# Reordering the steps of a software-pipelined attention stage on all engines

## What was changed

The order of the work within a step is changed on all five engines of the attention phase: where the residuals and probabilities are loaded and stored, when the piece of the next phase's weights is loaded and split (one step earlier), when x of the next pair is measured, normalised and turned (the first transpose goes ahead of the last product of the queries), when scores and weighting take their turns, when the low part of the output of tile 1 is taken (in its own step and not the next), and how the exponentials interleave with the keys and queries. The division of tile 0, e = 1 moves from GpSimd to VectorE. The copy of the values no longer waits for the weighting of the pair before.

```diff
--- before.py
+++ after.py
@@ -1170,19 +1170,20 @@
             def pair_step(n):
                 if is_pair(n - 1):
                     store_probs(n - 1, 0, 1)
+                    load_probs(n - 1, 0, 0)
                 if is_pair(n - 2):
-                    load_residual(n - 2, 1)
                     store(n - 2, 0)
                 if is_pair(n - 1):
                     load_probs(n - 1, 0, 1)
-                    load_probs(n - 1, 0, 0)
                     store_probs(n - 1, 1, 0)
                     store_probs(n - 1, 1, 1)
-                    load_residual(n - 1, 0)
-                    load_probs(n - 1, 1, 0)
-                    load_probs(n - 1, 1, 1)
                 if is_pair(n - 2):
                     store(n - 2, 1)
+                if is_pair(n - 1):
+                    load_probs(n - 1, 1, 0)
+                    load_residual(n - 1, 0)
+                    load_probs(n - 1, 1, 1)
+                    load_residual(n - 1, 1)
                 if is_pair(n):
                     store_probs(n, 0, 0)
 
@@ -1224,10 +1225,10 @@
                 pool.wait_ge(max_done, 2 * (TPP * n + tile) + e + 1)
                 nc.gpsimd.tensor_scalar(negmax[:, heads], smax[:, heads], -scale, 1.0, ALU.mult, ALU.mult).then_inc(negmax_done, 1)
 
-            def divide(n, tile, e):
+            def divide(n, e):
 
                 heads = slice(HALF * e, HALF * (e + 1))
-                pool.wait_ge(inv_done, 2 * (TPP * n + tile) + e + 1)
+                pool.wait_ge(inv_done, 4 * n + 2 + e + 1)
                 half = probs[:, e, :, :, :].rearrange("p c h i -> p h c i")
                 nc.gpsimd.tensor_tensor(half, half, inv[:, heads].unsqueeze(2).unsqueeze(3).to_broadcast([P, HALF, NSQ, SQ]),
                                         ALU.mult).then_inc(pool_divided, 1)
@@ -1249,29 +1250,27 @@
                 if is_turned(n + 1):
                     load_x(n + 1, 1)
                 if is_pair(n - 1):
-                    piece_low(n - 1)
+                    negative_max(n - 1, 1, 1)
                 if is_turned(n + 1):
                     rstd_of(n + 1, 0)
                 if is_pair(n - 1):
-                    negative_max(n - 1, 1, 1)
-                    divide(n - 1, 1, 0)
+                    divide(n - 1, 0)
                 if is_turned(n + 1):
                     rstd_of(n + 1, 1)
                 if is_pair(n - 1):
-                    divide(n - 1, 1, 1)
-                if is_pair(n - 2):
-                    add_bias(n - 2, 1)
-                if is_pair(n):
+                    divide(n - 1, 1)
+                if is_pair(n):
+                    piece_low(n)
                     negative_max(n, 0, 0)
-                    load_piece(n)
-                if is_pair(n - 1):
-                    add_bias(n - 1, 0)
+                if is_pair(n + 1):
+                    load_piece(n + 1)
                 if is_pair(n):
                     negative_max(n, 0, 1)
                 if is_turned(n + 2):
                     load_x(n + 2, 0)
-                if is_pair(n):
-                    divide(n, 0, 1)
+                if is_pair(n - 1):
+                    add_bias(n - 1, 0)
+                    add_bias(n - 1, 1)
 
         @block.tensor
         def _(pe):
@@ -1371,16 +1370,19 @@
                     keys_queries(n, 4)
                     keys_queries(n, 5)
                     keys_queries(n, 6)
+                if is_turned(n + 1):
+                    turn(n + 1, 0)
+                if is_pair(n):
                     keys_queries(n, 7)
                 if is_turned(n + 1):
-                    turn(n + 1, 0)
                     turn(n + 1, 1)
                 if is_pair(n - 2):
                     project(n - 2, 1)
+                if is_pair(n):
+                    scores(n, 0)
                 if is_pair(n - 1):
                     weigh(n - 1, 0)
                 if is_pair(n):
-                    scores(n, 0)
                     values(n, 0)
                     values(n, 1)
                 if is_pair(n - 1):
@@ -1434,8 +1436,6 @@
             def copy_values(n, tile):
 
                 act.wait_ge(v_done, TPP * n + tile + 1)
-                if not is_first(n):
-                    act.wait_ge(out_done, TPP * (n - 1) + tile + 1)
                 nc.scalar.activation(v[:, tile, :], value_bank(tile), ACT.Copy).then_inc(v_ready, 1)
 
             def out_high(n, tile):
@@ -1466,47 +1466,50 @@
                 pass
 
             def pair_step(n):
-                if is_pair(n - 1):
-                    piece_high(n - 1)
-                if is_pair(n):
+                if is_pair(n):
+                    piece_high(n)
                     kq_high(n, 0)
+                if is_pair(n - 1):
+                    exponentials(n - 1, 1, 0, FIRST_HEADS)
+                if is_pair(n):
                     kq_high(n, 1)
-                if is_pair(n - 1):
-                    exponentials(n - 1, 1, 0, FIRST_HEADS)
-                if is_pair(n):
                     kq_high(n, 2)
                 if is_pair(n - 1):
                     exponentials(n - 1, 1, 0, LAST_HEADS)
                 if is_pair(n):
                     kq_high(n, 3)
+                if is_pair(n - 1):
+                    exponentials(n - 1, 1, 1, FIRST_HEADS)
+                if is_pair(n):
                     kq_high(n, 4)
                 if is_pair(n - 1):
-                    exponentials(n - 1, 1, 1, FIRST_HEADS)
                     exponentials(n - 1, 1, 1, LAST_HEADS)
                 if is_pair(n):
                     kq_high(n, 5)
                     kq_high(n, 6)
+                if is_turned(n + 1):
+                    modulate(n + 1, 0)
+                if is_pair(n):
                     kq_high(n, 7)
                 if is_turned(n + 1):
-                    modulate(n + 1, 0)
                     modulate(n + 1, 1)
                 if is_pair(n - 1):
                     out_high(n - 1, 0)
                 if is_pair(n):
                     exponentials(n, 0, 0, FIRST_HEADS)
-                    copy_values(n, 0)
                     exponentials(n, 0, 0, LAST_HEADS)
+                    exponentials(n, 0, 1, FIRST_HEADS)
                 if is_turned(n + 1):
                     x_high(n + 1, 0)
                 if is_pair(n):
-                    exponentials(n, 0, 1, FIRST_HEADS)
                     exponentials(n, 0, 1, LAST_HEADS)
+                    copy_values(n, 0)
                 if is_turned(n + 1):
                     x_high(n + 1, 1)
+                if is_pair(n - 1):
+                    out_high(n - 1, 1)
                 if is_pair(n):
                     copy_values(n, 1)
-                if is_pair(n - 1):
-                    out_high(n - 1, 1)
 
             schedule(act, first, pair_step)
 
@@ -1557,9 +1560,8 @@
                 dve.wait_ge(exp_done, 2 * row + e + 1)
                 nc.vector.reciprocal(inv[:, heads], rowsum[:, heads]).then_inc(inv_done, 1)
 
-            def divide(n):
-
-                e = 0
+            def divide(n, e):
+
                 heads = slice(HALF * e, HALF * (e + 1))
                 invert(n, 0, e)
                 dve.wait_ge(inv_done, 4 * n + e + 1)
@@ -1569,10 +1571,7 @@
 
             def turn_probs(n, tile, e):
 
-                if tile == 0 and e == 0:
-                    dve.wait_ge(dve_divided, n + 1)
-                else:
-                    dve.wait_ge(pool_divided, 3 * n + 2 * tile + e)
+                dve.wait_ge((dve_divided, pool_divided)[tile], 2 * n + e + 1)
                 half = probs[:, e, :, :, :].rearrange("p c h i -> p (c h i)")
                 nc.vector.transpose(half, half).then_inc(probs_turned, 1)
 
@@ -1606,34 +1605,33 @@
                     turn_probs(n - 1, 0, 1)
                 if is_pair(n):
                     kq_low(n, 0)
+                if is_pair(n - 1):
+                    row_max(n - 1, 1, 1)
+                if is_pair(n):
+                    kq_low(n, 1)
                 if is_turned(n + 1):
                     stats(n + 1, 0)
                 if is_pair(n):
-                    kq_low(n, 1)
-                if is_pair(n - 1):
-                    row_max(n - 1, 1, 1)
-                if is_pair(n):
                     kq_low(n, 2)
                 if is_pair(n - 1):
                     invert(n - 1, 1, 0)
                 if is_pair(n):
                     kq_low(n, 3)
+                if is_turned(n + 1):
+                    normalise(n + 1, 0)
+                    stats(n + 1, 1)
+                if is_pair(n):
                     kq_low(n, 4)
-                if is_pair(n - 2):
-                    out_low(n - 2, 1)
-                if is_turned(n + 1):
-                    stats(n + 1, 1)
-                    normalise(n + 1, 0)
                 if is_pair(n - 1):
                     invert(n - 1, 1, 1)
+                if is_pair(n):
+                    kq_low(n, 5)
                 if is_turned(n + 1):
                     normalise(n + 1, 1)
```

(36 more changed lines are left out.)

## The program it belongs to

```python
x = L0(x)                                  # two gated MLPs with adaptive layernorm
xn = layernorm(x) * (1 + scale) + shift    # scale, shift from cond_1024
q, k, v = (xn @ wq + bq), (xn @ wk + bk), (xn @ wv + bv)    # 16 heads of 32
attn = softmax(q @ k.T / sqrt(32))         # 128 x 128 for each head and sequence
x = x + (attn @ v) @ wo + bo
x = x + gelu(modulate(layernorm(x)) @ w1 + b1) @ w2 + b2
```

## Baseline

| | before |
|---|---|
| median of 3 runs | 2005.36 us (2003.32 to 2007.56) |
| the profiled execution | 2007.56 us, span 2005.8 us |
| granted TensorE clock, mean | 0.988 |
| PE busy | 1922.8 us (96%) |
| DVE busy | 1198.5 us (60%) |
| ACT busy | 714.4 us (36%) |
| POOL busy | 519.6 us (26%) |

### One profiled run, no edit

How to read it: one execution, slowest core, us unless ns; L and a number is a source line. 1 busy time by engine, 2 the same in 40 slices (tenths; PEclk the granted TensorE clock), 3 DMA queues, 4 the chain that set the end, 5 groups by cost and what they waited for, 6 DMA issues and landing times. The chain is left out here.

```text
span 2005.8 us, 33328 instructions
## 1 busy us (share of the span) xinstructions
PE 1922.8 (96%) x11346; PEld 1589.9 (79%) x11346; DVE 1198.5 (60%) x2012; ACT 714.4 (36%) x2104; POOL 519.6 (26%) x588
## 2 busy tenths in 40 slices
PE   6899999999999998999999999699999999999999
PEld 4678888887888887888888888578888888888887
DVE  6667777766777763777877877464352525345322
ACT  3222233332222332777777777331221212122111
POOL 4223333322222221444444444310110101011100
PEclk9999999999999998999999999799999999999999
DMA  8455544444455441566666666631020201102000
GB/s 297 147 158 163 172 155 148 151 146 137 157 167 168 152 137 56 183 206 198 196 207 198 194 209 200 200 104 58 27 79 6 84 26 58 52 31 75 9 22 21
DMA packets 202320, 258.57 MB, mean 129 GB/s; under 512 B 14124, under 2 KB 126344, under 8 KB 202248
## 3 DMA queue, kind: packets, MB, share of 16 engines
q1 hardware_dynamic: 188008, 214.59, 32.4%
q0 software_dynamic: 12080, 38.87, 6.7%
q10 hardware_dynamic: 2160, 4.20, 0.6%
HBM read 166.38 MB, written 91.23 MB: 128 GB/s over the span
## 5 line engine op out<-in xcount | busy, mean ns | idle before, releaser
L617 PE MATMUL mlp_y<-weights,mlp_h 128*128 128x512 f32 x1536 | 382.2, 399 | 14.8 <-DVE mlp_h L854 13.5
L617 PE MATMUL ffn_y<-weights,ffn_h 128*128 128x512 f32 x1536 | 377.4, 395 | 1.4 <-DVE ffn_h L854 1.4
L594 PE MATMUL mlp_m<-xn,weights 128*128 128x512 f32 x1536 | 370.0, 392 | 5.6 <-DVE xn L842 5.6
L594 PE MATMUL ffn_m<-xn,weights 128*128 128x512 f32 x1536 | 371.9, 392 | 3.1 <-PEq L145 3.1
L617 PEld LDWEIGHTS mlp_y<-weights,mlp_h 128*128 128x128 f32 x1536 | 290.7, 190 | 88.1 <-issue 9.9
L617 PEld LDWEIGHTS ffn_y<-weights,ffn_h 128*128 128x128 f32 x1536 | 288.2, 188 | 70.7 <-DVE ffn_h L854 2.2
L594 PEld LDWEIGHTS mlp_m<-xn,weights 128*128 128x128 f32 x1536 | 289.2, 189 | 69.2 <-DVE xn L842 6.0
L594 PEld LDWEIGHTS ffn_m<-xn,weights 128*128 128x128 f32 x1536 | 290.3, 189 | 66.1 <-issue 3.5
L730 ACT ACTIVATE ffn_g<-ffn_m,vecs 128x512 f32<-128x512 f32 x128 | 88.1, 688 | 553.5 <-PE ffn_m L594 551.8
L852 DVE CAST ffn_h<-ffn_g 128x512 fp32r<-128x512 f32 x128 | 57.6, 450 | 377.3 <-ACT ffn_g L730 376.5
L730 ACT ACTIVATE mlp_g<-mlp_m,vecs 128x512 f32<-128x512 f32 x128 | 87.8, 686 | 373.7 <-PE mlp_m L594 364.8
(11 more groups left out here) (126 smaller groups left out, 1978.9 us busy)
## 6 DMA issues: line engine op xcount, KB each, us to landing
turned_probs<-att_probs SPq DMA_DIRECT2D x64, 512.0 KB, 3.0
x_tiles<-x SPq DMA_DIRECT2D x98, 256.0 KB, 3.7
x<-x_tiles SPq DMA_DIRECT2D x96, 256.0 KB, 3.7
mlp_bias<-gate_bias_rows POOLq DMA_DIRECT2D x64, 256.0 KB, 4.0
x_tiles<-turned_probs SPq DMA_DIRECT2D x64, 256.0 KB, 4.0
probsT_room<-turned_probs SPq DMA_DIRECT2D x64, 256.0 KB, 4.3
turned_squares<-mlp_xhat SPq DMA_DIRECT2D x62, 256.0 KB, 3.2
mlp_xmod<-turned_squares SPq DMA_DIRECT2D x62, 256.0 KB, 2.9
```

Source lines behind the costliest of these rows:

```text
L594: last = nc.tensor.matmul(m1_ps[:, c % 2, :], st.tiles[0](a, k, c), xn[:, parity, b, k, :], start=s == 0, stop=s == len(steps) - 1)
L617: last = nc.tensor.matmul(y_ps[:, tile, :], h[:, c % 2, a, tile * P:(tile + 1) * P], st.tiles[1](b, c), start=c == 0 and s == 0, stop=c == ...
```

## On the chip

Run time went up by 1.4%.

| | before | after |
|---|---|---|
| median | 2006.07 us (4 runs, 2003.32 to 2007.56) | 2033.73 us (4 runs, 2031.88 to 2036.63) |
| ratio after/before | | 1.0139 (95% interval 1.0128 to 1.0151) |
| span of the profiled execution | 2005.8 us | 2029.6 us |
| first product of the keys to first product of the feed-forward phase | 775.35 to 1290.08: 514.7 us | 771.08 to 1313.48: 542.4 us |

The kernel is 27.7 us slower, and the attention phase is longer by the same 27.7 us. In the profiled execution the phase ahead of it happened to be 4.3 us shorter, so the spans differ by only 23.8 us.

A forecast was written before the change was run, and what follows sets the result against it. TensorE was taken as the bound of the attention stage. From 2005.4 us, a longer wait for the second normalise (+3) and a shorter end of the stage (-2) gave 2006 us, range 1990 to 2014.

The forecast's parts named there:

- the divide moved from GpSimd to VectorE is off the path: Attention stage: the divide, 1.90 us on GpSimd, was claimed to be off the path once on VectorE; no term in the sum.
- Everything else that the change reorders runs beside a busy TensorE: Attention loop: TensorE's only idle time is one 1.1 us wait per pair, so the gain is capped at 15.4 us.
- VectorE's two normalises of the next pair's x stay held by GpSimd's divides: Attention loop: tile 0's normalise would be held to about 994.2 us, as tile 1's was (2.16 instead of 0.54 us).
- The wait for the second normalise would grow by 0.2 us: TensorE's wait before the next pair's transposes, 1.1 us, was to stay and be 0.2 us longer: 14 x 0.2 = +3 us.
- The first transpose, moved ahead, fills no idle time: Attention loop, TensorE: the first transpose, moved ahead of the last product of the queries, was to fill no idle time.
- The end of the phase: TensorE's single 7.4 us wait: earlier weight piece, probability load and normalise may give back about 2 us.

## Review

### Why the prediction was wrong

It forecast 2006 us, with a range from 1990 to 2014 us; measured were 2033.73 us, 27.7 us or 1.39% slower than before. (x of each pair is split into a high part and a low part, the rest that the high part leaves. VectorE makes the low part, and TensorE's first product of the keys needs it.)

**Main cause.** The change moves GpSimd's two bias additions to the end of a step and a divide of the probabilities to VectorE at the same moment. The two meet in all 15 steps that have additions. In one of them, the additions run from 923.30 to 925.83 us, the divide is issued at 923.32 and lasts 3.60 us instead of 1.22. The two engines are kept in step here: the additions stand behind a load that waits for the low part of tile 0 of the next pair's x, and on VectorE the divide stands right behind that same low part. The low part of tile 1 stands behind the divide, and TensorE, which bounds the kernel here, waits 1.41 us for it at the head of each pair's products. With nothing else altered but these additions moved to other places in GpSimd's list, the divide took 1.22 us again, the wait was gone, and the kernel took 2001.48 us, 32 us less than the changed kernel and 0.2% less than the kernel before. The Trainium skill, SBUF — State Buffer, section "SBUF: two separate sides", has it that a VectorE instruction with two SBUF inputs and a GpSimd instruction that reads SBUF block each other, the second to issue until the first is done. The traces agree that the second to issue is held, and they show more than that for its end: VectorE's divide waited for both back-to-back additions (2.53 us) and not for the first alone.

**The step that failed: "the divide moved from GpSimd to VectorE is off the path".** It was priced by what it takes off GpSimd. What it sets on VectorE was not followed to the low part of x behind it, nor was it asked what GpSimd would be doing at that moment in its new list. The prediction knew the effect, as its own row showed a normalise of 2.16 us beside a divide of GpSimd, but applied it to the normalises only. What the runs showed in place of "off the path": the moved divide lasts 3.60 us, and TensorE waits 1.4 us behind it in each step. Even with no collision this divide is not free in the old order: moved to VectorE alone in the kernel before, it gave a wait of 0.89 us a step and 2021.69 us.

**"Everything else that the change reorders runs beside a busy TensorE": wrong.** The one wait per step, for the second normalise, was taken as the only place where a reordering can count. But in the kernel before the low part of x ended at 984.58 us, 0.39 us ahead of the product that needs it at 984.97. A margin that small is a second critical place, although the list of waits shows nothing there. The collision's delay of 2.4 us went through it. In the timeline of the kernel before it can be seen:

```profile
983.93 0.65 DVE L1538 TENSOR_TENSOR xn<-x_tiles,xn 128x512 fp32r<-128x512 f32 x1
...
984.97 11.78 PE L1280 MATMUL att_banks<-xn,weights 128*128 128x256 f32 x96
```

**VectorE's two normalises of the next pair's x stay held by GpSimd's divides: right.** They took 1.96 and 1.83 us, where an undisturbed one took 0.54. The second statistics, which stand behind the first normalise, were to start about 0.2 us later for it, and did: 9.2 us behind the first product of the keys, after 9.0 before.

**The wait for the second normalise would grow by 0.2 us: wrong in sign, small in size.** It fell from 1.10 to 0.67 us. Part of this is no gain, as TensorE now comes to it later: the eighth product of the queries starts 0.68 us behind the early transposes (906.29 to 906.97 us), against 0.41 us (902.76 to 903.17) with the additions moved out of the way. From the first product to the projection the step got 0.15 us shorter, and 0.40 us with the additions moved.

**"The first transpose, moved ahead, fills no idle time": nothing speaks against it.** With the additions out of the way the kernel took 2001.48 us with the early transpose and 2003.32 us without it, and the intervals of the two overlap.

**Not forecast: the clock.** The new wait was followed in four of the loop's steps by a fall of the granted clock from 2.4 to 1.2 GHz for about 3 us, 1.23 us lost each time, about 5 us in all. In the loop of the kernel before, with its shorter idle of 1.1 us, it never fell. With the additions out of the way it fell only in the second step, where it falls in the changed kernel too, and not in the steady loop.

**The end of the phase: wrong.** 2 us were to come back there; it grew by 2.5 us, and the longest wait from 7.39 to 9.95 us. With the additions moved the end was 0.6 us longer than before the change, and that wait 7.55 us. So 1.9 of the 2.5 us go with the collision, and the new order gave nothing back there even without it.

What is shown: the additions' place costs 32 us, more than the whole loss of 27.7 us. What is only reckoned from single traces: how the loss splits in the longer step (17 us), the clock (5 us), the first steps (3 us) and the end (2.5 us). With the additions moved the steps and the clock came back whole, of the first steps 1.4 us, and of the end 1.9 us.

### What to carry to other kernels

When work moves from GpSimd to VectorE, or a list of either is reordered, lay the two new lists side by side in time and look for pairs that both read SBUF. A wait that ties the two engines to the same event brings such a pair together in every step. Price a collision of a VectorE operation with two inputs in SBUF at the rest of all that GpSimd has queued back to back, and follow it on VectorE to the operation behind it that the bounding engine needs. And look for places with small margins as well as for waits: an operand that was ready 0.4 us ahead of its use is on the path of any change that delays it by more.

### What the runs showed of the hardware

- A VectorE operation with two SBUF inputs, issued while GpSimd added or divided, waited in these runs until GpSimd had finished all the additions and divides that it ran without a gap. Of the low part of x, 0.68 us of work lasted 4.12 us beside two additions and a divide (busy 962.24 to 966.61 us), ending 0.55 us behind them; the divide of 3.60 us ended 1.09 us behind the two additions.
- The normalise, with one input of 128x512 and two columns of scalars, was held as well, but not for so long. Issued at 907.46 us in the changed kernel, it ended at 909.29, 0.28 us behind GpSimd's divide, although GpSimd went on at 908.96 without a gap. That next operation of GpSimd, the splitting of a weight piece, took 1.46 us instead of the 1.31 us that it has in the kernel before, where it meets no normalise. So here VectorE got in between two back-to-back operations of GpSimd.
- A transpose, also with one input, was not held: of 128x1024 it took 1.23 us beside GpSimd's splitting of a weight piece, as it does alone. What sets it apart from the normalise no run here shows.

```profile
908.96 1.46 POOL L1239 TENSOR_TENSOR weights<-att_stage,weights 128x512 fp32r<-128x512 f32 x1
909.21 1.23 DVE L1576 STREAM_TRANSPOSE att_probs<-att_probs 128x1024 f32<-128x1024 f32 x1
```

The two lines are of the changed kernel's timeline.

- A collision can outweigh the work itself: 1.2 us a step taken off VectorE made the kernel 18 us slower, because the operation that met GpSimd was then the one that TensorE waits for.
